# The second expert product in f16 halves, with all step places searched anew

### What is the reference?

```python
def _L0_ffn_ref(x, gate_w, ws_in, vs_in, ws_out, e_win, e_vin, e_wout):
    b, s, d, H, E, K = *x.shape, 128, 16, 4
    xf = x.reshape(b * s, d)
    g = jax.nn.sigmoid(xf @ gate_w.T)
    topv, topi = jax.lax.top_k(g, K)
    wn = topv / jnp.sum(topv, axis=-1, keepdims=True)
    combine = jnp.zeros_like(g).at[jnp.arange(b * s)[:, None], topi].add(wn)
    hin = jnp.einsum('td,edh->eth', xf, e_win)
    vin = jnp.einsum('td,edh->eth', xf, e_vin)
    h = silu(hin) * vin * combine.T[:, :, None]
    routed = jnp.einsum('eth,ehd->td', h, e_wout)
    shared = silu(xf @ ws_in) * (xf @ vs_in) @ ws_out
    return (shared + routed).reshape(b, s, d)

x = x + ga * attn(layernorm(x) * (1 + ca) + sa)      # selective scan: 512 channels x 16 states
x = x + gb * _L0_ffn_ref(layernorm(x) * (1 + cb) + sb, ...)
```

### Which lines change?

The hidden activations and the output weights are each split into an f16 high part and an f16 low part, and one fp32 matmul becomes three f16 matmuls (high x high, low x high, high x low). For that, ACT copies the product of a unit out of its PSUM bank as the high part and DVE subtracts to get the low part; the weighing on POOL moves ahead of the product with the second half, which is now written in place in the bank. The output weights are split once at the start, in the buffers of the router's weights. The fold of a constant into the shared weights moves into `e_mul`. The router's scratch moves into `zg`. `dt_low` waits for both copies of `dt_high`. All places in the order of steps have new values.

```diff
+NACT, NACT16 = 3, 2
...
-                (at + 1.3 + TICK, ("expert_out", t, u))]
+                (at + 1.9, ("e_high", t, u)), (at + 2.2, ("e_low", t, u)), (at + 1.9 + TICK, ("expert_out", t, u))]
...
-            out.append((at + 1.1, ("e_weigh", t, u)))
+            out.append((at + 0.97, ("e_weigh", t, u)))
...
-LEAD_P0, LEAD_P, LEAD_M = 6.1001, 7.9891, 2.1125
-TICK, ROUTED, UNITS_END = 1.4758, 16.0, 63.872
-SOFT = 45.5812
-Z_AHEAD, Y_SOON, Y_LATE = 0.2928, 0.2445, -0.1899
-SLOT = 70.6876
...
+LEAD_P0, LEAD_P, LEAD_M = 4.5128, 7.9757, -5.7141
+TICK, ROUTED, UNITS_END = 1.4541, 16.0099, 63.7983
+SOFT = 45.5151
+Z_AHEAD, Y_SOON, Y_LATE = -1.2735, -5.4082, 0.7445
+SLOT = 68.7979
...
-    out += [(SLOT - 2, 0, 0, ("eout_load",)), (SLOT + 20, 0, 0, ("eout_fold",))]
...
+        out += [(at - 9.5, 0, 0, ("eo_load", n)), (at + 3, 0, 0, ("eo_high", n)), (at + 3.6, 0, 0, ("eo_low", n))]
...
-         ... "expert_in": ("e_tanh", "e_act", "e_mul"), ...
+         ... "expert_in": ("e_tanh", "e_act", "e_mul", "e_high", "e_low"), ...
...
-        eout_sb = sb("eout_sb", [P, 2 * NPAIR, DM])
+        eout_w16 = [sb(f"eout_w_{n}", [P, NALL, DM], F16) for n in ("high", "low")]
...
+        act16 = [sb(f"act_{n}", [P, NACT16, HALF], F16) for n in ("high", "low")]
...
-        rt = [sb(f"rt{n}", [P, NJ, NE]) for n in range(4)]
+        rt = [zg[:, 0, NJ * NE * n:NJ * NE * (n + 1)].rearrange("p (j e) -> p j e", j=NJ) for n in range(4)]
...
                     def e_weigh(t, u):
...
-                        pool.wait_ge(*bank_read(("expert_in", t, u)))
-                        place = act[:, u % 3, :]
+                        pool.wait_ge(sem["e_acted"], UNITS * nM(t) + u + 1)
+                        place = act[:, u % NACT, :]
                         pool.tensor_tensor(place, place, w_sb[:, k % NWROWS, n % WROWS, :], ALU.mult).then_inc(sem["e_weighed"], 1)
...
                     def e_tanh(t, u):
...
-                        ac.wait_ge(sem["expert_out_done"], max(0, n - 2))
-                        ac.activation(act[:, u % 3, :], bank(key)[:, 0:HALF], ACT.Tanh, scale=0.5 / LIFT).then_inc(sem["e_tanhed"], 1)
+                        ac.wait_ge(sem["e_muled"], max(0, n - NACT + 1))
...
+                        ac.activation(act[:, u % NACT, :], bank(key)[:, 0:HALF], ACT.Tanh, scale=0.5 / LIFT).then_inc(sem["e_tanhed"], 1)
+
+                    def e_high(t, u):
+                        n = UNITS * nM(t) + u
+                        ac.wait_ge(sem["e_muled"], n + 1)
+                        ac.wait_ge(sem["expert_out_done"], max(0, n - NACT16 + 1))
+                        ac.activation(act16[0][:, u % NACT16, :], bank(("expert_in", t, u))[:, HALF:CH], ACT.Copy).then_inc(sem["e_high_done"], 1)
...
                     def e_mul(t, u):
+                        if expert_of(u) < NE:
+                            v.wait_ge(sem["e_weighed"], routed(t, u) + 1)
+                            share = 1.0
+                        else:
+                            v.wait_ge(sem["e_acted"], UNITS * nM(t) + u + 1)
+                            share = 0.5 / LIFT ** 3
+                        place = bank(("expert_in", t, u))[:, HALF:CH]
+                        v.scalar_tensor_tensor(place, act[:, u % NACT, :], share, place, ALU.mult, ALU.mult).then_inc(sem["e_muled"], 1)
+
+                    def e_low(t, u):
                         key = ("expert_in", t, u)
-                        v.wait_ge(sem["e_acted"], UNITS * nM(t) + u + 1)
-                        place = act[:, u % 3, :]
-                        v.tensor_tensor(place, place, bank(key)[:, HALF:CH], ALU.mult).then_inc(bank_read(key)[0], 1)
+                        v.wait_ge(sem["e_high_done"], UNITS * nM(t) + u + 1)
+                        v.tensor_tensor(act16[1][:, u % NACT16, :], bank(key)[:, HALF:CH], act16[0][:, u % NACT16, :], ALU.subtract).then_inc(bank_read(key)[0], 1)
...
                     def expert_out(t, u):
...
-                        if e < NE:
-                            pe.wait_ge(sem["e_weighed"], routed(t, u) + 1)
-                        else:
-                            pe.wait_ge(*bank_read(("expert_in", t, u)))
+                        pe.wait_ge(*bank_read(("expert_in", t, u)))
...
                         for n in range(2):
-                            last = pe.matmul(moe_ps[:, n, :], act[:, u % 3, n * P:n * P + P], eout_sb[:, e, :],
-                                             start=first and n == 0, stop=u % NALL == NALL - 1, skip_group_check=True)
+                            for m, (a, w) in enumerate(((0, 0), (1, 0), (0, 1))):
+                                last = pe.matmul(moe_ps[:, n, :], act16[a][:, u % NACT16, n * P:n * P + P], eout_w16[w][:, e, :],
+                                                 start=first and n == 0 and m == 0, stop=u % NALL == NALL - 1 and m == 2, skip_group_check=True)
```

More of the change, by code:

```diff
@@ L160 @@
-PLACE = {"b_load_0": 0.173, "b_load_3": -0.295, "b_load_4": 0.013, "b_load_7": 1.807, "c_scale_2": 0.046, "carry_0": -0.001,
[52 rows of a table removed]
-FIRST = {"b_store": 0.125, "dt_bias": 0.034, "dt_high": -0.092, "dtp": 0.026, "ein_low": -4.541, "h_rms": 0.889, "h_scale": 0.293,
-         "hn_high": -0.177, "hn_low": -1.03, "in_low": -1.842, "r_add": -0.475, "soft_ln": -0.603, "tap": 0.219, "u_tanh": 1.112,
-         "x_load": 0.132, "x_rstd": 5.921, "x_scale": -0.544, "xi": 2.127, "xi_copy": 0.024}
-LAST = {"e_mul": -0.008, "e_weigh": -0.199, "expert_in": -0.512, "expert_out": -0.749, "h2_high": 0.25, "h2_low": 0.658, "h2_t": 0.387,
-        "op_gate": -0.447, "out_add": 0.012, "r_load": -3.075, "w_load": 0.015, "w_store": -2.166, "w_t": -0.691, "x1_norm": -0.005,
-        "x1_rstd": -1.397, "x1_stat": 0.167, "y_evac": 0.514, "z": -0.362}
@@ L219 @@
-START = {"constants": 0.018, "ct_tanh": -1.588, "first_loads": 5.582, "fold": 1.987, "in_high": -3.563, "in_low": 0.718, "mod0": 0.251,
-         "mod_rows": -0.032, "mod_store": -0.045, "mods": 1.704, "out_scale": -2.535}
+LEAD_P0, LEAD_P, LEAD_M = 4.5128, 7.9757, -5.7141
[3 more added lines that the diff above has]
+SLOT = 68.7979
+SHIFT = {"a_made": -12.666, "b_load": 2.182, "b_store": 3.255, "c_add": 0.843, "c_scale": 0.586, "carry": -0.15, "constants": 2.7,
+         "ct_silu": -12.304, "ct_tanh": 13.381, "delta": 0.287, "dt_bias": -1.1, "dt_high": -1.402, "dt_low": 1.081, "dtp": -1.234,
+         "du": -0.976, "e_act": -0.16, "e_high": 0.034, "e_low": -0.056, "e_mul": -0.019, "e_tanh": -0.275, "e_weigh": 0.166,
+         "ein_high": -7.931, "ein_load": 21.108, "ein_low": -4.108, "eo_high": -9.233, "eo_load": -0.84, "eo_low": -1.886,
+         "eout_fold": 0.63, "eout_load": -0.11, "exp": 0.912, "expert_in": -0.063, "expert_out": 0.539, "first_loads": 5.579,
+         "fold": 10.778, "gather": 0.59, "h2_high": -0.394, "h2_low": -0.49, "h2_scale": -0.812, "h2_t": -0.149, "h_rms": 0.747,
+         "h_scale": -0.84, "h_square": -0.197, "hn_high": -2.25, "hn_low": -1.288, "hn_t": -2.516, "in_high": 5.309, "in_low": 4.235,
+         "logit": -0.087, "logit_exp": 1.425, "mod0": -1.473, "mod0_gate": 7.815, "mod0_rows": -23.727, "mod_m_load": -2.557,
+         "mod_p_load": 1.712, "mod_rows": 1.563, "mod_store": 11.542, "mods": 2.344, "norm_lift": -7.617, "op": 0.372, "op_gate": 0.524,
+         "out_add": 1.325, "out_gate": -0.037, "out_scale": -3.031, "out_store": 2.503, "r_add": 2.563, "r_gate": -1.198, "r_load": 3.998,
+         "r_store": 4.321, "router": 1.739, "rows": 0.395, "scaled": 0.198, "scan": -0.153, "skip": -2.104, "skip_evac": -1.33,
+         "skip_t": -1.653, "soft_exp": -2.0, "soft_ln": -0.435, "tap": -0.879, "u": -1.714, "u_tanh": -1.208, "w_evac": -0.465,
+         "w_load": 0.919, "w_store": -8.698, "w_t": 0.722, "x1": 1.126, "x1_norm": 0.258, "x1_rstd": 1.093, "x1_stat": 1.011,
+         "x_load": -4.747, "x_norm": -0.396, "x_rstd": -1.256, "x_scale": -0.844, "x_shift": 0.696, "x_stat": -1.625, "xd": -0.424,
+         "xd_evac": -1.507, "xd_t": -0.578, "xd_t_evac": 0.974, "xi": -0.439, "xi_center": -1.058, "xi_copy": -1.126, "y_evac": 0.521,
+         "y_gate": -0.135, "y_t": 0.554, "z": -0.925, "z_gate": -0.694, "z_tanh": -0.727}
@@ new lines @@
+PLACE = {"b_load_0": 4.305, "b_load_1": -2.038, "b_load_2": 0.654, "b_load_3": 0.721, "b_load_4": 5.662, "b_load_5": 1.587,
[41 rows of a table added]
+         "e_weigh_8": -1.602, "e_weigh_9": 0.248, "ein_high": 0.449, "ein_load": -0.443, "ein_low": 0.117, "eo_high": 6.979,
[19 rows of a table added]
+         "in_high": 1.893, "in_low": 3.652, "logit": 0.676, "logit_exp": -0.282, "mod_m_load": -5.225, "mod_p_load": 9.323, "op_0": 0.007,
+         "op_1": 1.181, "op_2": -4.826, "op_3": 0.029, "op_gate_0": -0.436, "op_gate_1": 1.274, "op_gate_2": -6.019, "op_gate_3": 0.036,
+         "out_add_0": -0.481, "out_add_1": 0.253, "out_gate_0": -0.069, "out_gate_1": 0.523, "out_store_0": 1.51, "out_store_1": -3.727,
```

(71 more changed lines are left out.)

### What did one profiled run look like?

The page is one execution under the profiler, slowest core; times in us unless marked ns, Lnnn a source line. Parts: engine busy times, 40 slices in busy tenths (PEclk is TensorE's granted clock), DMA queues, the critical chain, the costliest instruction groups (busy, mean ns, idle before and its releaser), DMA issues.

```text
span 2978.4 us, 52216 instructions
## 1 busy us (share of the span) xinstructions
PE 2431.5 (82%) x16084; PEld 1908.7 (64%) x16084; DVE 2277.2 (76%) x3495; ACT 2129.4 (71%) x4033; POOL 2397.0 (80%) x2382
## 2 busy tenths in 40 slices
PE   3557988888797888979888797888979788897879
PEld 1335767667576665757667575766757666676767
DVE  4777778787787878778787877878777787877753
ACT  4786877778686777868677787767868777785641
POOL 1887898889788888888888888888978878897842
PEclk7657999999899999999999899999989999998999
DMA  1775777867676785767677677776757777676841
GB/s 67 195 172 127 167 159 164 179 135 161 147 170 157 165 177 132 163 158 162 155 156 178 138 163 158 156 171 150 167 135 169 160 165 172 135 159 140 179 102 57
DMA packets 154563, 455.99 MB, mean 153 GB/s; under 512 B 22280, under 2 KB 24968, under 8 KB 154032
## 3 DMA queue, kind: packets, MB, share of 16 engines
q0 software_dynamic: 73728, 268.47, 48.2%
q1 hardware_dynamic: 80560, 184.20, 19.9%
HBM read 166.29 MB, written 17.87 MB: 62 GB/s over the span
## 4 chain that ended last, share of the span: by engine, by line
POOL 21%; issue 20%; PE 18%; DVE 15%; ACT 14%; DMA 6%; DVEq 1%; POOLq 0%; ACTq 0%; SPq 0%
POOL db_sb L669 10%; PE bank_ps L1413 8%; DVE states L1150 5%; PE moe_ps L1431 4%; POOL y_sb L681 3%; POOL act L712 3%; DMA y_sb<-c_rows 3%; DMA th_p<-x_dram 3%; ACT c_rows L886 3%; ACT da_ps L913 3%; PE rows_ps L1349 2%; DVE bank_ps L1097 2%; POOL y_sb L690 2%; DVE act L1231 2%; DVE act L1237 1%
## 5 line engine op out<-in xcount | busy, mean ns | idle before, releaser
L669 POOL TENSOR_TENSOR db_sb<-du_sb,b_sb 128x512 f32<-128x512 f32 x1024 | 1575.2, 1710 | 80.3 <-DVE states L1150 79.8
L886 ACT ACTIVATE c_rows<-rows_ps,xd_sb 128x512 f32<-128x512 f32 x1024 | 684.8, 684 | 186.4 <-PE rows_ps L1349 93.9
L1349 PE MATMUL rows_ps<-ident,states 128*128 128x128 f32 x4096 | 646.8, 291 | 177.6 <-ACT c_rows L886 104.9
L913 ACT ACTIVATE da_ps<-delta,a_sb 128x512 f32<-128x512 f32 x1024 | 704.4, 692 | 93.2 <-DVE states L1150 91.5
L712 POOL TENSOR_TENSOR act<-act,w_sb 128x256 f32<-128x256 f32 x512 | 580.8, 1185 | 224.7 <-DMA w_sb<-w_dram 119.4
L681 POOL DMA_DIRECT2D y_sb<-c_rows x512 | 608.2, 1195 | 149.9 <-DMA y_sb<-c_rows 77.1
L1431 PE MATMUL moe_ps<-eout_sb,act 128*128 128x256 f32 x2304 | 621.5, 395 | 103.8 <-POOL act L712 101.6
L1150 DVE TENSOR_TENSOR_SCAN states<-da_ps,carry,db_sb 128x512 f32<-128x512 f32 x512 | 649.3, 1276 | 54.1 <-ACT da_ps L913 52.3
L1349 PEld LDWEIGHTS rows_ps<-ident,states 128*128 128x128 f32 x4096 | 512.6, 150 | 273.8 <-DVE states L1150 123.6
L1413 PE MATMUL bank_ps<-h2T_high,ein_w_high 128*128 128x256 f16 x2304 | 643.2, 279 | 36.0 <-DVE h2T_low L1133 15.0
L1150 DVE TENSOR_TENSOR_SCAN states<-da_ps,db_sb 128x512 f32<-128x512 f32 x512 | 617.4, 1215 | 69.2 <-ACT da_ps L913 68.3
(11 more groups left out here) (169 smaller groups left out, 2633.8 us busy)
## 6 DMA issues: line engine op xcount, KB each, us to landing
y_sb<-c_rows POOLq DMA_DIRECT2D x512, 512.0 KB, 5.5
b_sb<-b_dram SPq DMA_DIRECT2D x128, 512.0 KB, 5.1
w_sb<-w_dram SPq DMA_DIRECT2D x256, 256.0 KB, 4.4
th_p<-x_dram SPq DMA_DIRECT2D x16, 512.0 KB, 8.2
r_dram<-conv SPq DMA_DIRECT2D x16, 512.0 KB, 2.8
x<-r_dram SPq DMA_DIRECT2D x16, 512.0 KB, 5.8
out_dram<-x SPq DMA_DIRECT2D x32, 256.0 KB, 2.3
mod_p<-mod_dram SPq DMA_DIRECT2D x7, 384.0 KB, 11.2
```

Source lines behind the costliest of these rows:

```text
L669: pool.tensor_tensor(db_sb[:, n % NDB, :], du_sb[:, slots[t][0][0], b, :], b_sb[:, k % NBPAIR, s % BPAIR, :], ALU.mult).then_inc(sem["scal ...
L886: ac.activation(c_rows[:, n % NCR, j % CPAIR, :], rows_ps[j % 2][:, :], ACT.Copy, scale=xd_sb[:, slots[t][0][0], j, s:s + 1]).then_inc(sem ...
L913: ac.activation(da_ps[n % NDA][:, :], delta[:, slots[t][0][0], b, :], ACT.Exp, scale=a_sb[:, b, s:s + 1]).then_inc(sem["exp_done"], 1)
L1349: last = pe.transpose(rows_ps[j % 2][:, b * P:b * P + P], states[:, step % 2 * NB + b, j * P:j * P + P], ident[:, :])
```

### What were the times without the change?

| | before |
|---|---|
| median of 3 runs (lowest to highest) | 2981.22 us (2980.82 to 2988.78) |
| profiled execution, its span | 2980.19 us, 2978.4 us |
| busy: PE, PEld | 2431.5 us (82%), 1908.7 us (64%) |
| busy: DVE, ACT, POOL | 2277.2 us (76%), 2129.4 us (71%), 2397.0 us (80%) |
| mean granted clock of TensorE | 0.922 |
| second product, L1431, 2304 instructions | 621.5 us busy on PE |
| ACT e_tanh L979 waiting for PE expert_in L1413 | 198.1 us in 175 waits |
| POOL e_weigh L712 waiting for DVE e_mul L1237 | 104.5 us in 105 waits |

### What happened to the run time?

Run time went down by 1.8%.

The changed kernel takes 2931.99 us (2922.58 to 2934.04, four runs) against 2983.82 us before (four runs): ratio 0.9824, 95% interval 0.981 to 0.9839. The prediction of 2935 us lies 3 us from that; its terms, as the experiments show, lie much further from what happened.

The account below looks back on a forecast made before the run. The prediction took no single engine to bound the kernel, with the chain of waits passing between POOL, PE, DVE and ACT. From 2981 us it took 47 us for PE's shorter product, giving about 2935 us, range 2865 to 3035.

Parts of the forecast that it names:

- a third of PE's gain is path: Second product on PE: about 125 us less, a third counted in 15 slots (39 us), all in the last (8).
- the added ACT and DVE work is hidden: One more ACT copy and DVE subtraction per unit, 219 and 240 us in all, fit idle time and cost nothing.
- the prediction's own rival: Added copy and subtraction lie on the path: 47 and 43 us against 27 gained, about 3045 us; chance of slower 0.33.

### Why the time came out near 2935 us, and the reasons given did not hold

The main cause of the faster time is the new order of work, with the buffers and the order inside a unit that came with it, not the f16 product; that the forecast of 2935 us came within 3 us of it is luck. With the fp32 product put back in the new order, with as many buffers for the hidden activations and the weighing on POOL still ahead of the DVE product with the second half, the kernel took 2867.99 us against 2985.08 us for the kernel before: 117 us won. The f16 split then costs 64 us of that and leaves 2931.99 us.

- **That a third of PE's gain is path failed; the price of the gain was about right.** The prediction took 0.22 us a unit, about 125 us in all, off PE, and PE's busy time did fall by 122 us, though 38 of these came with the new order, as PE was busy for 2393.2 us with fp32 there. It counted a third as path in all slots but the last and all of it in the last, 47 us. With about this relief alone (the old kernel's fp32 product on 192 of 256 columns, 81 us less busy time on PE) the gain was 13.5 us (2985.08 to 2971.57). A fourth f16 product in the changed kernel put PE back to 2421.0 us busy and cost 10 us. PE's busy share of 82% did not tell what its time was worth.
- **That the added ACT and DVE work is hidden failed.** 31 and 41 us idle in a stretch of 170 us, on DVE and ACT, looked like room for 15 and 14. The two operations came at the price set for them (237 and 221 us in all), and no engine came near 90% over the span (DVE 83%, POOL 82%, PE 79%, ACT 78%), yet they were not hidden. The split costs 64 us net of what PE gives back. With the copy and the subtraction cut to 16 of 256 columns, which takes 107 us off ACT and 123 us off DVE, the time was 2886.49 us: about 45 us of it are this busy time. About a fifth of the time removed was on the path. That is the proportion on which the prediction's own rival stood (15% of path for 76% busy on DVE), which asked 90 us for all the added work: against the 64 us measured net of PE's relief, that price was better than nothing at all, though its total of 3045 us missed the gain of the order as well.
- **The new places were not priced at all.** The prediction gave them no term. They are worth more than all the terms it had, but not alone. With the old work and three buffers the new places take 2948.85 us, ratio 0.9877; two more buffers make it 2905.09 us, 0.9747; the weighing ahead of the product, in the places that were searched for it, 2867.99 us, 0.9615. Each of these three steps is worth 37 to 39 us by the ratios. The same two buffers in the old places gave nothing (ratio 1.0006), so the second step needs the first; the weighing first was not tried with fp32 in the old places. In the first two of these runs steps had to move from the searched places to meet their waits, so the parts are less sure than the whole.
- **The two mistakes met.** 47 us were forecast for PE and nothing for the rest. In its place stand 117 us from the order and its buffers and 64 us lost to the split, which leaves 53 us by these medians. Nothing in the prediction says that these two should nearly cancel to 47: the figure held by luck, the account did not.

What the buffers did in the new places is seen in one wait. With three of them and the old work, ACT's Tanh waits 247.6 us for the second product that frees its buffer; with five that wait is gone, and the time is 39 us less by the ratios. In the old places it was 1.9 us with three, so two more had little to remove.

Of the waits that shrank, one follows the places. The weighing on POOL waits 119.4 us for its weights in the kernel before, 118.5 to 139.4 us in the three other kernels in the old places, and 26.3 to 56.2 us in all six in the new ones; with the old work and three buffers there it is 32.4 us, in a kernel 36 us faster. Two others do not. In the changed kernel the scan waits 8.6 us for the exponential in place of 120.6, and the row scaling 8.7 us for its transfers in place of 84.5. But with the split in the old places, in a kernel 478 us slower than the one before, these were small too (38.2 and 13.4 us), and with the old work in the new places the first was as before (123.4 us). And POOL's wait for the DVE step ahead of the weighing grew with the change, from 104.5 to 188.7 us. So that the order gave the gain is shown by the times; how, only in part.

POOL's busy time is the same with and without the change (2396.4 and 2397.0 us, and 2395.5 us with the fp32 product in the new order), so each of these spans differs from the next by POOL's idle time, which says where the time is missing and not why: 581 us before, 524 us after, 465 us with fp32 in the new order.

Which of the some 770 steps of a slot brought the gain was not tried. Nor was fp32 with the weighing first and only three buffers, or in the old places.

The Trainium skill, in "FP8 and Floating Point Precision", section "TensorE Precision Notes", lists true fp32 as four passes, of high and low halves with one another. The trace agrees: the two instructions of one fp32 matmul of 256 columns take 0.43 us, and four f16 matmuls 0.11 us apart 0.44 us. So three f16 products can save a quarter of this product's time on PE at most.

The Trainium skill, in "Perfetto Trace Analysis", section "Identifying the Most-Contended Engine", says that the busy share of matmuls is not a good measure of how close a kernel is to the roofline. In this case the share was no measure of what PE's time was worth either: PE had the highest before (82%), and 81 us less of it, with the product on 192 of 256 columns, gave 13.5 us.

### What carries over to other kernels?

Where four engines stand between 71% and 82% busy and each waits for the others in a fixed order, price an engine's time by a run that shortens only that engine's work; here it was a tenth to a sixth of PE's busy time (10 us for 112, 13.5 us for 81), against the third that was assumed. Idle time in an engine is not room for more work when another engine's step waits for that work. When a change comes with a new order, put the old operation back into the new order before giving the operation the credit: here that run was 64 us faster than the change.

### What was not expected of the hardware and the kernel?

Two more buffers were worth nothing in one order of work (ratio 1.0006) and 39 us in another (ratio 0.9877 to 0.9747), where they removed a wait of 247.6 us. And 112 us more on PE, from 79% to 82% busy, cost 10 us: PE's largest wait for the subtraction fell from 110.1 to 67.0 us, so much of the added time filled gaps in which PE waited in any case.
